# First attention: sums of the exponentials and squares taken by ScalarE's accumulator, one activation per head

**Profile.** One profiled execution on the slowest core, in us unless ns is written; L12 is line 12 of the kernel. 1 busy time (PEld: TensorE's weight loads), 2 busy tenths in 40 slices (PEclk: granted clock), 3 DMA queues, 4 the chain that ended last, 5 costly groups with the idle time before them and its releaser, 6 DMA issues.

```text
span 252.2 us, 5342 instructions; the slowest of 8 cores (244.9 to 252.2 us)
## 1 busy us (share of the span) xinstructions
PE 204.0 (81%) x2188; PEld 162.5 (64%) x2188; DVE 172.9 (69%) x286; ACT 101.3 (40%) x199; POOL 104.3 (41%) x104
## 2 busy tenths in 40 slices
PE   7395979988696969688988698079968599789895
PEld 2375857776685848566765488079968586676552
DVE  0319997997888898978897853089675525682393
ACT  2245604625454543628457114003218331524452
POOL 4014894967575646482655674000035360000000
PEclk9779799999999999979999999659999989959999
DMA  6399994894044004240000069940000000000001
GB/s 109 90 266 348 334 347 178 235 303 172 3 169 166 1 3 142 64 139 3 0 3 0 1 186 310 327 188 3 0 0 1 3 0 0 3 5 5 0 0 42
DMA packets 6327, 26.15 MB, mean 104 GB/s; under 512 B 752, under 2 KB 2752, under 8 KB 4512
## 3 DMA queue, kind: packets, MB, share of 16 engines
q1 hardware_dynamic: 5312, 23.32, 29.0%
q0 software_dynamic: 704, 2.13, 2.4%
q10 hardware_dynamic: 288, 0.37, 1.0%
HBM read 25.55 MB, written 0.26 MB: 102 GB/s over the span
## 4 chain that ended last, share of the span: by engine, by line
PE 36%; issue 14%; DVE 12%; ACT 9%; DMA 8%; POOL 6%; SPq 0%; POOLq 0%; ACTq 0%; DVEq 0%
DMA w1r<-in_w1i 8%; PE banks L993 6%; PE banks L394 5%; PE banks L494 3%; ACT w_hi L598 2%; PE banks L441 2%; PE banks L108 2%; ACT ex L632 2%; POOL w_lo L308 2%; POOL rstd L333 2%; PE banks L1353 1%; PE banks L1390 1%; POOL og L338 1%; DVE og L795 1%; PE banks L1672 1%
## 5 line engine op out<-in xcount | busy, mean ns | idle before, releaser
L308 POOL TENSOR_TENSOR w_lo<-w_lo_raw,w_hi 128x1024 fp32r<-128x1024 f32 x12 | 31.0, 2584 | 11.3 <-ACT w_hi L598 11.3
L598 ACT ACTIVATE w_hi<-w_lo_raw 128x1024 fp32r<-128x1024 f32 x26 | 26.2, 1049 | 12.0 <-DMA w_lo_raw<-in_w_slices 12.0
L719 DVE TENSOR_TENSOR w_lo<-w_lo_raw,w_hi 128x1024 fp32r<-128x1024 f32 x14 | 27.1, 1935 | 2.8 <-ACT w_hi L598 2.8
L394 PE MATMUL banks<-hs_hi,w_hi 128*128 128x256 f32 x64 | 20.1, 314 | 8.0 <-ACT v_s L590 7.1
L108 PE MATMUL banks<-zeros 128*128 128x512 bf16 x78 | 22.4, 435 | 1.3 <-POOL zeros L293 1.3
L394 PEld LDWEIGHTS banks<-hs_hi,w_hi 128*128 128x128 f32 x64 | 13.1, 205 | 10.7 <-ACT v_s L590 9.3
L394 PE MATMUL banks<-hs_hi,w_lo 128*128 128x256 f32 x64 | 18.9, 295 | 0.0
L394 PE MATMUL banks<-hs_lo,w_hi 128*128 128x256 f32 x64 | 18.9, 295 | 0.0
L318 POOL TENSOR_TENSOR turned<-turn_x1c,turn_x2s 128x512 f32<-128x512 f32 x7 | 10.9, 1557 | 16.1 <-DVE turn_x2s L737 16.1
L494 PE MATMUL banks<-wo,ogT_s 128*128 128x256 f32 x64 | 17.2, 399 | 0.0
L632 ACT ACTIVATE ex<-ok,mn 128x64 f32<-128x64 f32 x32 | 8.5, 337 | 18.9 <-DVE mn L805 18.9
(11 more groups left out here) (262 smaller groups left out, 615.9 us busy)
## 6 DMA issues: line engine op xcount, KB each, us to landing
w_lo_raw<-in_w_slices SPq DMA_DIRECT2D x12, 1024.0 KB, 10.2
tern_raw<-in_w SPq DMA_DIRECT2D x3, 768.0 KB, 10.1
wo<-in_wo SPq DMA_DIRECT2D x1, 2048.0 KB, 25.3
wo<-in_att_w SPq DMA_DIRECT2D x1, 1536.0 KB, 21.2
w1r<-in_w1i SPq DMA_DIRECT2D x1, 1408.0 KB, 19.5
w_lo_raw<-in_w_slices SPq DMA_DIRECT2D x2, 512.0 KB, 7.6
w2r<-in_w2i SPq DMA_DIRECT2D x1, 704.0 KB
wo<-in_att_b SPq DMA_DIRECT2D x1, 512.0 KB, 23.2
```

The source lines that it names most:

```text
L308: pool.tensor_tensor(low_part(n, 1), raw(n, 1), high(n, 1).bitcast(F32), ALU.subtract).then_inc(w_low_b, 1)
L394: x = pe.matmul(banks_of(j)[half][:, p * TOK:(p + 1) * TOK], w[:, slot, at:at + P], h[:, c, :], start=(n == 0), stop=(n == len(terms) - 1))
L598: act.activation(high(n, half), raw(n, half), ACT.Copy).then_inc(w_first, 1)
L719: dve.tensor_tensor(low_part(n, half), raw(n, half), high(n, half).bitcast(F32), ALU.subtract).then_inc(w_low_a, 1)
```

**Timings so far.**

| what | value |
|---|---|
| median of 3 runs | 255.87 us (254.22 to 257.29) |
| span of the profiled execution, core 0 | 252.2 us |
| spans of the 8 cores in it | 244.9 to 252.2 us |
| PE, VectorE, ScalarE, GpSimd busy | 204.0, 172.9, 101.3, 104.3 us |

**Task.**

```python
z = cumlogsumexp(s, axis=time);  es = exp(s);  enz = exp(-z)
ok = enz * einsum('bhtj,bhjm->bhtm', where(mask, q @ k.T * scale, 0), es)
qv = softmax(ok, axis=-1)                       # sum over 64 slots per head
W2 = where(mask, einsum('bhtm,bhjm->bhtj', qv * enz, es), 0)
o = einsum('bhtj,bhjd->bhtd', W2, v)
o_n = o * rsqrt(mean(o * o, axis=-1) + EPS) * g_norm_weight   # sum over 128 columns per head
out = (o_n * silu(g)) @ Wo.T
```

**Change tried.** Each head's exponential and square is one activation with `accum_out`, which writes the head's sum to `sm` or `ms`. The square of all four heads was one activation and is now four. VectorE's two sums and their semaphores are dropped; what waited for them waits for the operation after.

```diff
             pe.wait_ge(w2_mask, i + 1)
             pe.wait_ge(v_ev, i + 1)
             pe.wait_ge(o_gate, i)
-            pe.wait_ge(o_sq, i)
+            pe.wait_ge(o_sq, HQ * i)
             for h in range(HQ):
                 for b in range(P // TW2):
                     toks = slice(b * TW2, (b + 1) * TW2)
...
         def exps(i):
             act.wait_ge(ok_min, i + 1)
             act.wait_ge(p_z, i)
-            act.wait_ge(p_sum, i)
+            act.wait_ge(p_eps, i)
             for h in range(HQ):
                 cols = slice(h * M0, (h + 1) * M0)
-                act.activation(ex[:, cols], ok[:, cols], ACT.Exp, scale=-1.0, bias=s.mn[:, h:h + 1]).then_inc(ok_exp, 1)
+                act.activation(ex[:, cols], ok[:, cols], ACT.Exp, scale=-1.0, bias=s.mn[:, h:h + 1],
+                               accum_out=s.sm[:, h:h + 1]).then_inc(ok_exp, 1)
         def pT_out(i):
             act.wait_ge(w2_mm, i)
...
         def square(i):
             act.wait_ge(o_mm, i + 1)
-            act.wait_ge(o_ms, i)
-            act.activation(sq[:, :], OO[:, :], ACT.Square).then_inc(o_sq, 1)
+            act.wait_ge(o_eps, i)
+            for h in range(HQ):
+                cols = slice(h * DK, (h + 1) * DK)
+                act.activation(sq[:, cols], OO[:, cols], ACT.Square, accum_out=s.ms[:, h:h + 1]).then_inc(o_sq, 1)
         def ogT_out(i):
...
         def gated(i):
             dve.wait_ge(g_silu, i + 1)
-            dve.wait_ge(o_sq, i + 1)
+            dve.wait_ge(o_sq, HQ * (i + 1))
             dve.wait_ge(ogT_tr, i)
             dve.tensor_tensor(og[:, :], OO[:, :], gs[:, i % 2, :], ALU.mult).then_inc(o_gate, 1)
...
             dve.tensor_tensor(uT[rows, :], AW[rows, 0:TOK], uT[rows, :].bitcast(F32), ALU.subtract).then_inc(uT_ev, 1)
         def norm_sum(i):
-            dve.wait_ge(o_sq, i + 1)
-            dve.tensor_reduce(s.ms[:, :], heads(sq[:, :]), AX.X, ALU.add).then_inc(o_ms, 1)
-            dve.wait_ge(o_ms, i + 1)
+            dve.wait_ge(o_sq, HQ * (i + 1))
             dve.wait_ge(p_eps, i + 1)
             dve.wait_ge(o_rstd, i)
             dve.scalar_tensor_tensor(out=s.mse[:, :], in0=s.ms[:, :], scalar=1.0 / DK, in1=s.sme[:, :],
...
         def slot_sum(i):
             dve.wait_ge(ok_exp, HQ * (i + 1))
             dve.wait_ge(o_eps, i)
-            dve.tensor_reduce(s.sm[:, :], heads(ex[:, :]), AX.X, ALU.add).then_inc(p_sum, 1)
-            dve.wait_ge(p_sum, i + 1)
             dve.scalar_tensor_tensor(out=s.sme[:, :], in0=s.sm[:, :], scalar=RMS_EPS, in1=s.sm[:, :],
                                      op0=ALU.mult, op1=ALU.mult).then_inc(p_eps, 1)
```

More of the change, by code:

```diff
@@ L256, in attention0 @@
     ok_mm, ok_z, ok_min, ok_exp = [sem(n) for n in ("ok_mm", "ok_z", "ok_min", "ok_exp")]
-    p_sum, p_eps, p_z = sem("p_sum"), sem("p_eps"), sem("p_z")
+    p_eps, p_z = sem("p_eps"), sem("p_z")
     w2_mm, w2_mask = sem("w2_mm"), sem("w2_mask")
-    o_mm, o_sq, o_ms, o_eps, o_rstd, o_gate, o_norm = [
-        sem(n) for n in ("o_mm", "o_sq", "o_ms", "o_eps", "o_rstd", "o_gate", "o_norm")]
+    o_mm, o_sq, o_eps, o_rstd, o_gate, o_norm = [
+        sem(n) for n in ("o_mm", "o_sq", "o_eps", "o_rstd", "o_gate", "o_norm")]
     last_og = sem("last_og")
```

**Predicted.** Each of eight attention steps is bound by a loop across engines, not one engine. Exponentials +6.4 us, late squares +1.0 and last step +0.4 sum to +7.8, taken as +7: 262.9 us, range 256.5 to 268.5.

**After the run.** New time over old: 1.0153, so slower.

The kernel takes 259.77 us in place of 256.56 us in the same comparison: ratio 1.0153, 95% interval 1.0089 to 1.0216, so 2.3 to 5.5 us slower. The ratio leaves out slow executions, so it is not the quotient of the two medians; it is worth 3.9 us. Forecast were 262.9 us and slower by over 1%. The profiled execution spans 258.3 us on its slowest core (252.2 before).

What follows compares the result with a forecast made beforehand.

Steps and rivals of the forecast that it cites:

- VectorE's freed 8.7 us buy almost nothing: The two sums, 0.68 + 0.41 us per step, leave VectorE while it waits for ScalarE, so almost no gain.
- The exponentials cost 0.9 us per step: Four exponentials per attention step take 2.0 us instead of 1.06, on the path in about seven of eight steps: +6.4 us.
- The hand-over: On ScalarE, each activation ends and hands over its sum before the next starts: 0.16 us each, an estimate.
- The squares spill 0.5 us into each of the two late steps: Four squares take 1.7 us instead of 0.59; free where ScalarE waits 2.38 us, +1.0 in two late steps with 0.65.
- the last step, where +0.4 was forecast: Last attention step, with square, sum and norm in series: squares +1.1, VectorE's sum -0.68, so +0.4 us.
- The rival: Hand-over free and VectorE sets the step: most of 8.7 us comes off, 249 us; chance of over 1% faster 0.08.

**Why the prediction was right on the place of the cost, and too high in its size.**

The main cause: the change puts four accumulator reads of ScalarE between VectorE's `mn` and ScalarE's `v_s`, the copy that TensorE waits for in every step. With the reads, the way from the first exponential to `v_s` is 1.65 us instead of 1.28, and each of the seven steps from one `v_s` to the next is 0.36 to 0.39 us longer, +2.6 us in all; the last stretch, from the last `v_s` to the start of the last `ogT_s`, gains 0.2 us back, so that this path through the attention is 2.4 us longer. A kernel whose only edit was a useless 0.37 us of ScalarE work at that place, with both sums still on VectorE, had the same steps (90.92 us against 90.85) and was 1.45% slower (1.0% to 1.9%), the change 1.5% (0.9% to 2.2%).

**VectorE's freed 8.7 us buy almost nothing** was right in the main. In the change VectorE waits 1.41 us for ScalarE's `gs` in a middle step instead of 0.43. With both sums left out and nothing in their place the kernel was 0.8% faster (0.3% to 1.3%), its path 1.05 us shorter: 0.72 us in the last stretch, where the square's sum stands in series, and 0.39 us in one step, in which VectorE's subtraction `w_lo` ahead of `mn` took 2.9 us instead of 3.3. In the change that subtraction took 3.3 us again, so this gain is not in it. With the accumulators as in the change and the two sums done on VectorE all the same, the path was 0.8 us longer than the change's.

**The exponentials cost 0.9 us per step**, for four spacings of 0.50 us instead of 0.27, was the step that failed: the mechanism held, and the term was 0.37 us, 2.6 us over seven steps where 6.4 stood (7 x 0.9 is 6.3). The hand-over was mis-sized: it was thought to wait until the activation had ended, then to add 0.16 us, for which no run had a number. (The old spacing, taken as 1.06 / 4 = 0.27 us, is (1.06 - 0.33) / 3 = 0.24, which alone would have made the forecast larger.) The trace shows a read starting 0.24 us into an activation of 0.33 us, and the next activation starting 0.09 us after that. So a read of 0.19 us costs 0.09 us, a head takes 0.33 us instead of the 0.50 forecast, and four of them and their reads delay `v_s` by 1.65 - 1.28 = 0.37 us. The Trainium skill's page "ScalarE: Activation LUTs", section "What ACT_TABLE_LOAD costs", gives 280 ns + 0.833 ns per column for an ACTIVATE with a pointer operand as bias, which is 333 ns at 64 columns, and an overlap of about 93 ns between neighbours; the trace agrees in both (0.33 us for one, 0.24 us from one to the next, where 333 - 93 = 240 ns). If the same overlap holds for a read, a read of 187 ns adds 94 ns, an estimate from that page's figure; the trace shows 0.09 us.

**The squares spill 0.5 us into each of the two late steps** failed with the same term: the four squares take 1.04 us by their activations, 1.14 with the last read, not 1.7, where one square took 0.59, and the 0.65 us that ScalarE waited there hold the growth. With the squares alone accumulated the kernel was unchanged (ratio 0.998, 0.994 to 1.003) and its steps were 88.30 us against 88.24. In the last step, where +0.4 was forecast, the square's growth is less than the sum that goes: -0.2 us.

**The rival** said that VectorE sets the steps and that most of the 8.7 us come off. Leaving both sums out altogether gave 254.33 us, not 249. VectorE does stand on the loop, but by other work: in a middle step before, its `w_lo` of 3.29 us, `ok` and `mn` follow each other without a gap, and ScalarE waits 2.71 us for `mn`. The two sums lie behind that.

The sum forecast 7.8 us, taken as 7; the path lost 2.4 us. The measured 2.3 to 5.5 us has its centre at 3.9, so part of the nearness to the forecast came from a term that was not in it, and that part is luck. In the profiled executions the four kernels with longer steps had 14 to 19 drops of TensorE's clock in the attentions of the eight cores, the three others 10 or 11; between the kernel before and the change the drops cost 16.8 - 11.6 = 5.2 us more over eight cores, 0.65 us for a core on average. One profile for each kernel is thin evidence, and no experiment held the clock fixed: that longer steps bring more drops, and that this fills the gap, stays open. Drops are not likely to be all of it: without the sums the path was 1.05 us shorter with 10 drops against 11, yet the time fell by 2.1 us, and in all five kernels whose path moved by over 1 us the time moved 1.6 to 2.0 times as much. The path begins with the first `v_s` and ends with the attention, so what the first step and the later stages add is not in it. How much is spread of the measurement is open too: the path's 2.4 us lie just inside the interval.

**What to carry to other kernels.**

A sum moved into another engine's accumulator is not free even when that engine is 40% busy: ask whether the activation stands between the last arrival it waits for and the copy that the next engine waits for. Here the same kind of edit cost 2.6 us on the exponentials and nothing on the squares, which run while ScalarE would wait anyway; the squares' half alone keeps the time of the kernel before. And an engine that ends its work waiting for another (VectorE for `gs`) shows before any edit that relief there will turn into more waiting.

**What the runs showed of the hardware.**

`accum_out` on ScalarE is a second instruction in the records, ACTIVATION_READ_ACCUMULATOR: 187 ns behind a 128x64 exponential from SBUF, 212 ns behind a 128x128 square from PSUM. What follows a read starts about 0.09 us after the read does, behind both (78.35 to 78.44 us and 126.24 to 126.33 us in the timelines). It does not lengthen the activation (337 ns mean with and without). The read starts before its own activation ends, so the two rows of the groups by line count part of it twice: for the eight groups of exponentials they grew by 8.2 us (8.5 to 10.7 + 6.0), the time that ScalarE is held by 8 x 0.37 = 3.0.

TensorE's granted clock fell for part of a step at different places on different cores, between its two levels of 2.4 and 1.2 GHz: 0.89 on average over a 15.40 us step that takes 14.20 us at 1.00. Inside that step it was at the lower level for this stretch:

```profile
66.20:69.30 3.10, 3.10 (x16) 3.10 (x16) 2.37 (x4) 0.00 (x0) 1.85 (x2) 0.50 0.02 5
```

TensorE had waited 2.40 us for `v_s`, had begun again at 64.96 us and was working when the clock fell. On another core it waited the same 2.40 us at the same place of the program and the clock held. The Trainium skill, "TensorE: Matmul & The Clock Gate", section "What's actually happening", describes a gate that lets only part of the clock's pulses through, according to how busy TensorE has been; that the granted clock changes in the records fits this, and what set off a drop here was not tested.
